# A Mamba-and-transformer block on one core: diagonals built in the projection stage, half of the clip shared, skip term and gate applied in the scan stage

## The edit

- Projections: GpSimd also builds the diagonals (128x816 bf16, 32 of them), and they are stored in DRAM in place of bt. They are loaded in the scan stage, 12 transfers beside the 12 of each half turn's ut; the 12 loads of bt a turn are gone.
- Scan: for half of the 64 strips the decay is made in two ScalarE passes, Relu(x+10) and then, chunk by chunk, Exp(x-10). VectorE clips only the other half.
- Scan: the PSUM copy becomes D\*x+y in two smaller instructions, and GpSimd multiplies by silu(z) in four 128x256 products a turn. Both inputs are loaded once a turn into one buffer each.
- Back to tokens: only y is loaded; the skip term and the gate are gone.

```diff
+            def diagonals(i, b):
+                pool.wait_ge(b_lo, i * B + b + 1)
+                for a in range(SUB):
+                    pool.tensor_tensor(dg[b][:, a], mask[:].unsqueeze(1).broadcast_to([P, 3 * NS, W1]), ...)
...
-EXPS_AT = [0, 0, 6, 5, 5, 6, 5, 5, 6, 5, 5, 6, 5, 5, 0, 0]
+DECAYS_AT = [0, 0, 4, 4, 4, 6, 5, 5, 6, 5, 5, 6, 5, 5, 4, 0]
+FLOOR_AT = {14: (16,), 15: (17, 18, 19, 20), 0: (5, 6, 7, 8), 1: (9, 10, 11, 12), 2: (13,), 3: (14,), 4: (15,)}
+NFL = 2 * NS
...
+            def load_u(k, v):
+                for j, (part, other) in enumerate(KCUT):
                     for b in range(B):
+                        sp.dma_start(diag[v][j * CH:(j + 1) * CH, :, b, :],
+                                     scr["dg"][other, b, bass.ds(k * TB + v * (TB // 2), TB // 2), :]
+                                     .rearrange("(c t) n -> t c n", t=CH)).then_inc(in_u[v], 16)
                         sp.dma_start(ut[v][j * CH:(j + 1) * CH, :, b, :], ...
...
             def turn(k, u, m, first, last):
                 if more(k, 2):
                     sp.wait_ge(exp_done, (k + 1) * NSTR)
                     load_d(k + 2, u)
                 if more(k, 1):
                     sp.wait_ge(fed, k * NH2 + NC_)
                     load_u(k + 1, 0)
                     sp.wait_ge(c_done, k * NH2 + NC_)
                     load_c(k + 1, 0)
                 if not first:
                     sp.wait_ge(y_out, 4 * k)
+                    load_x(k)
+                    sp.wait_ge(gated, MI * k)
+                    load_z(k)
                     store(k - 1, 1 - u)
-                if more(k, 2):
-                    sp.wait_ge(diag_done, (k + 1) * NH2)
-                    load_b(k + 2, u)
                 if more(k, 1):
                     sp.wait_ge(fed, (k + 1) * NH2)
                     load_u(k + 1, 1)
                     sp.wait_ge(c_done, (k + 1) * NH2)
                     load_c(k + 1, 1)
...
             load_d(1, 1)
-            load_b(1, 1)
             for b in range(B):
                 sp.dma_start(c_end[:, b], ...).then_inc(end_in, 16)
+            for name, tile in (("xc", x_end), ("zs", z_end)):
+                sp.dma_start(tile[:]..., scr[name][:, :, :, L:L + CH]...).then_inc(end_in, 16)
+            sp.dma_start(skip[:], w["skip"]).then_inc(end_in, 16)
+            load_x(0)
+            load_z(0)
...
@@ vector, scan stage
             def outputs(k, u, m, half, q):
+                dve.wait_ge(in_x, 16 * (k + 1))
...
-                dve.tensor_copy(ys[u][:, 2 * q:2 * q + 2, :, half * 64:half * 64 + 64], ...)
+                for d in range(2):
+                    last = dve.scalar_tensor_tensor(ys[u][:, 2 * q + d, :, now], xg[:, 2 * q + d, :, now],
+                                                    skip[:, 2 * q + d:2 * q + d + 1], src[:, d, :, now], ALU.mult, ALU.add)
...
-                own = ring_v[:, u * NC_ + h // 2, h % 2, :, 1:]
+                own = ring_v[:, u * NC_ + h // 2, h % 2, NFL:, 1:]
                 dve.tensor_scalar(own, own, DA_MIN, None, ALU.max).then_inc(clip_done, 1)
...
             dve.sem_inc(head_done, 2)
+            dve.wait_ge(end_in, 16 * (B + 3))
             for q in range(2):
                 dve.memset(ring_v[:, q * NC_:(q + 1) * NC_, :, :, 0], 0.0).then_inc(zero_done, 1)
...
@@ gpsimd, scan stage
                     pool.tensor_tensor(g, g, own, ALU.mult).then_inc(c_done, 1)
-                    if h + 3 < NH2:
-                        diagonal(k, u, m, h + 3)
-                    elif not last:
-                        diagonal(k + 1, 1 - u, m + u, h + 3 - NH2)
+                    if h >= NH2 - MI and not first:
+                        gate(k - 1, 1 - u, h - (NH2 - MI))
...
@@ back to tokens
-                    for name, tile, late in (("ys", yt[b], 1), ("xc", yx[b], 0), ("zs", yz[b], 0)):
-                        sp.dma_start(tile[:], scr[name][:, :, b, bass.ds(i * BLK + late, BLK)])
+                    sp.dma_start(yt[b][:], scr["ys"][:, :, b, bass.ds(i * BLK + 1, BLK)]).then_inc(y_in[b], 16)
```

More of the change, by code:

```diff
@@ L170, in projections @@
     b_rest = sb("pj_b_rest", [P, SUB, NS])
+    dg = [sb(f"pj_dg{b}", [P, SUB, 3 * NS, W1], BF16) for b in range(B)]
+    mask = sb("pj_mask", [P, W1], BF16)
+    zero = sb("pj_zero", [P, MI, CH])
     ps_x = [ps(f"pj_ps_x{j}", [P, BLK]) for j in range(2)]
@@ L209, in turn @@
                 rests(i, 0)
+                for b in range(B):
+                    diagonals(i, b)
+            pool.wait_ge(late_weights, 16 * len(late_loads))
             turn(0, True)
@@ L250, in turn @@
                 store_ut(i, 0)
+                for b in range(B):
+                    sp.wait_ge(dg_done, (i * B + b + 1) * SUB)
+                    for part in range(3):
+                        sp.dma_start(scr["dg"][part, b, bass.ds(i * BLK, BLK), :].rearrange("(a p) n -> p a n", p=P),
+                                     dg[b][:, :, part * NS:(part + 1) * NS, :].rearrange("p a n w -> p a (n w)"))\
+                          .then_inc(bc_stored[b], 16)
             for tile, src in loads:
@@ L255, in _ @@
                 sp.dma_start(tile[:], src).then_inc(late_weights, 16)
+            sp.wait_ge(zeroed, 2 * B + 1)
             for b in range(B):
-                sp.dma_start(scr["ct"][b, :, 0:CH], ident[2 * NS:3 * NS, 0:CH]).then_inc(ct_first, 16)
+                sp.dma_start(scr["ct"][b, :, 0:CH], ident[2 * NS:3 * NS, 0:CH]).then_inc(first_in, 16)
+                for name in ("xc", "zs"):
+                    sp.dma_start(scr[name][:, :, b, 0:CH], zero[:]).then_inc(first_in, 16)
             turn(0, True)
@@ L332, in _ @@
         def _(dve):
+            dve.memset(zero[:], 0.0).then_inc(zeroed, 1)
             for b in range(B):
@@ L512, in selective_scan @@
     ss, lg = ([sb(f"sc_{n}{b}", [P, MI]) for b in range(B)] for n in ("ss", "lg"))
+    xg, zg = sb("sc_xg", [P, MI, B, TB]), sb("sc_zg", [P, MI, B, TB])
+    skip = sb("sc_skip", [P, MI])
+    x_end, z_end = sb("sc_x_end", [P, MI, B, CH]), sb("sc_z_end", [P, MI, B, CH])
     c_end = sb("sc_c_end", [P, B, NS, CH])
     h_end = sb("sc_h_end", [P, B, MI, NS])
-    y_end = sb("sc_y_end", [P, MI, B])
+    y_end, g_end = sb("sc_y_end", [P, MI, B]), sb("sc_g_end", [P, MI, B])
     inp = [ps(f"sc_inp{b}", [P, 3 * BLK]) for b in range(B)]
@@ L521, in selective_scan @@
     consts, a_done, cleared, zero_done = (sem(f"sc_{n}") for n in "consts a cleared zeroed".split())
-    in_d, in_b = ([sem(f"sc_in_{n}{q}") for q in range(2)] for n in "db")
+    in_d = [sem(f"sc_in_d{q}") for q in range(2)]
     in_u, in_c = ([sem(f"sc_in_{n}{q}") for q in range(2)] for n in "uc")
-    diag_done, fed, scan_done, head_done = (sem(f"sc_{n}") for n in "diag fed scan head".split())
+    fed, scan_done, head_done = (sem(f"sc_{n}") for n in "fed scan head".split())
     sq_done, ss_done, lg_done, scl_done = (sem(f"sc_{n}") for n in "sq ss lg scl".split())
-    exp_done, clip_done, c_done, y_mm, y_out = (sem(f"sc_{n}") for n in "exp clip cmul y_mm y_out".split())
+    exp_done, floor_done, clip_done, c_done, y_mm, y_out = (
+        sem(f"sc_{n}") for n in "exp floor clip cmul y_mm y_out".split())
+    in_x, in_z, gated = (sem(f"sc_{n}") for n in "in_x in_z gated".split())
     stored = [sem(f"sc_stored{q}") for q in range(2)]
     end_in, end_head, end_mul, end_mm, end_out = (sem(f"sc_end_{n}") for n in "in head mul mm out".split())
-    IN_U, IN_B = 6 * B * 16, 6 * B * 16
+    IN_U = 2 * 6 * B * 16
     def turns(eng, turn):
@@ L695, in decays, with floors @@
                             act.wait_ge(y_mm, (k - 2) * 8 + 4 + d + 1)
-                    act.activation(ring_v[:, u * NC_:(u + 1) * NC_, :, x, 1:],
-                                   dl[u][:, d].rearrange("p b (c t) -> p c b t", t=CH), ACT.Exp,
-                                   scale=decay[:, x:x + 1]).then_inc(exp_done, 1)
+                    out = ring_v[:, u * NC_:(u + 1) * NC_, :, x, 1:]
+                    step = dl[u][:, d].rearrange("p b (c t) -> p c b t", t=CH)
+                    if x < NFL:
+                        act.activation(out, step, ACT.Relu, scale=decay[:, x:x + 1], bias=ten[:]).then_inc(exp_done, 1)
+                    else:
+                        act.activation(out, step, ACT.Exp, scale=decay[:, x:x + 1]).then_inc(exp_done, 1)
+            def floors(k, u, h):
+                if h == 0:
+                    act.wait_ge(exp_done, k * NSTR + NFL)
+                own = ring_v[:, u * NC_ + h // 2, h % 2, 0:NFL, 1:]
+                act.activation(own, own, ACT.Exp, bias=minus_ten[:]).then_inc(floor_done, 1)
             def turn(k, u, m, first, last):
@@ L707, in turn @@
                     act.activation(sq[b][:], ring_v[:, u * NC_ + h // 2, b, :, CH], ACT.Square).then_inc(sq_done, 1)
-                    done = sum(EXPS_AT[:h])
+                    done = sum(DECAYS_AT[:h])
                     if not last:
-                        decays(k + 1, 1 - u, m + u, done, done + min(1, EXPS_AT[h]), first)
```

(87 more changed lines are left out.)

82 lines of the change are left out of this document (34 added, 48 removed).

## The computation

```python
delta = jnp.clip(jax.nn.softplus(xc @ dt_proj_w.T + dt_proj_b), 0.0001, 10.0)
A = -jnp.exp(A_log)
...
def step(h, inp):
    d_t, B_t, C_t, x_t, flag = inp
    dA = jnp.exp(jnp.clip(d_t[..., None] * A, -10.0, 0.0))
    dBx = d_t[..., None] * B_t[:, None, :] * x_t[..., None]
    h = dA * h + dBx
    ...
    y_t = jnp.sum(C_t[:, None, :] * h, axis=-1) + D * x_t
    return (h, y_t)
...
y = y * jax.nn.silu(z)
out = y @ out_proj_w.T + out_proj_b
```

## Where the time went without the edit

| | |
|---|---|
| profiled execution, its time / its span | 3486.39 us / 3484.7 us |
| scan stage, first load issued (decay) | 405.85 us |
| first clip on VectorE / first scan | 436.98 us / 438.2 us |
| last scan of 256 starts | 1366.8 us |
| busy in 600 to 1200 us: VectorE, TensorE, GpSimd, ScalarE | 597.66, 453.57, 486.77, 398.47 us |
| TensorE clock granted in that stretch, DMA share | 0.93, 0.49 |
| y stored, last piece of the scan stage | 1386.6 us |
| output product (L890), first and last matmul start | 1419.2, 1527.3 us |
| DMA share in 1400 to 1450 and 1450 to 1500 us | 0.85, 0.68 |
| the output product's wait for the gate (L902), 8 times | 68.1 us |

### One profiled run, no edit

One profiled execution on the slowest core, in us unless ns is written; L12 is line 12 of the kernel. 1 busy time (PEld: TensorE's weight loads), 2 busy tenths in 40 slices (PEclk: granted clock), 3 DMA queues, 4 the chain that ended last, 5 costly groups with the idle time before them and its releaser, 6 DMA issues. The chain is left out here.

```text
span 3484.7 us, 50911 instructions
## 1 busy us (share of the span) xinstructions
PE 2553.6 (73%) x14867; PEld 1517.7 (44%) x14955; DVE 2246.1 (64%) x3649; ACT 1620.4 (47%) x3281; POOL 1364.5 (39%) x1064
## 2 busy tenths in 40 slices
PE   6888347777777777435753999899899997438994
PEld 3333136776676677333320333333333332435662
DVE  6555289999999997264444777677677772431222
ACT  3333557666767661122210566566566666301220
POOL 0111168888888885552550121221221222240003
PEclk9999669999999999767875999999999998758997
DMA  3333345454545442721333010110110100341013
GB/s 123 111 110 110 89 73 87 82 85 79 85 82 85 79 79 42 263 84 67 111 103 91 9 33 25 55 33 25 55 33 25 54 5 5 111 160 39 32 33 109
DMA packets 362446, 258.07 MB, mean 74 GB/s; under 512 B 196288, under 2 KB 317504, under 8 KB 361376
## 3 DMA queue, kind: packets, MB, share of 16 engines
q1 hardware_dynamic: 353424, 238.74, 27.2%
q0 software_dynamic: 8848, 17.18, 1.6%
HBM read 166.32 MB, written 89.53 MB: 73 GB/s over the span
## 5 line engine op out<-in xcount | busy, mean ns | idle before, releaser
L1458 DVE TENSOR_REDUCE at_pmx<-at_p 128x1 f32<-128x512 f32 (+3 forms) x1280 | 725.4, 607 | 300.7 <-PE at_p L1314 148.9
L1437 ACT ACTIVATE at_p<-at_p 128x1024 f32<-128x1024 f32 (+3 forms) x640 | 543.7, 893 | 272.0 <-PE at_p L1380 148.0
L821 POOL TENSOR_TENSOR sc_ring<-sc_ring,sc_ct 128x1024 f32<-128x1024 f32 x256 | 560.2, 2188 | 213.8 <-DVE sc_ring L748 212.8
L777 DVE TENSOR_TENSOR_SCAN sc_ring<-sc_ring,sc_inp 128x1088 f32<-128x1088 f32 x256 | 615.7, 2405 | 0.0
L650 PE MATMUL sc_py<-sc_ring,sc_ident 128*128 128x128 f32 x4096 | 559.5, 294 | 3.1 <-POOL sc_ring L821 3.1
L1314 PE MATMUL at_p<-at_k,at_q 96*128 96x512 bf16 (+3 forms) x1280 | 432.0, 366 | 149.5 <-DMA at_v<-scr_v 74.9
L650 PEld LDWEIGHTS sc_py<-sc_ring,sc_ident 128*128 128x128 f32 x4096 | 522.2, 205 | 3.9 <-POOL sc_ring L821 3.3
L696 ACT ACTIVATE sc_ring<-sc_dl,sc_decay 128x256 f32<-128x256 f32 x1024 | 446.1, 499 | 24.4 <-DMA sc_dl<-scr_dl 18.6
L634 PE MATMUL sc_inp<-sc_diag,sc_ut 96*128 96x272 bf16 (+4 forms) x1536 | 183.2, 257 | 293.4 <-POOL sc_diag L806 219.5
L1294 POOL TENSOR_TENSOR at_first<-at_ob,at_rec 128x512 f32<-128x512 f32 x32 | 40.7, 1271 | 816.1 <-ACT at_rec L1420 816.1
L1314 PEld LDWEIGHTS at_p<-at_k,at_q 96*128 96x128 bf16 x1280 | 115.7, 97 | 541.6 <-DVE at_pmx L1458 418.3
(11 more groups left out here) (229 smaller groups left out, 3606.6 us busy)
## 6 DMA issues: line engine op xcount, KB each, us to landing
sc_ct<-scr_ct SPq DMA_DIRECT2D x64, 512.0 KB, 17.2
sc_ut<-scr_ut SPq DMA_DIRECT2D x384, 64.0 KB, 3.3
scr_ut<-pj_ut SPq DMA_DIRECT2D x24, 512.0 KB, 4.0
scr_zs<-pj_zs SPq DMA_DIRECT2D x8, 1024.0 KB, 4.5
scr_xc<-pj_xc SPq DMA_DIRECT2D x8, 1024.0 KB, 5.0
scr_dl<-pj_dl SPq DMA_DIRECT2D x8, 1024.0 KB, 4.5
sc_dl<-scr_dl SPq DMA_DIRECT2D x16, 512.0 KB, 20.6
scr_ys<-sc_ys SPq DMA_DIRECT2D x16, 512.0 KB, 17.8
```

Of the source, the lines that this page charges most:

```text
L777: dve.tensor_tensor_scan(flat, flat, inp[b][:, 0:WS], 0.0, ALU.mult, ALU.add).then_inc(scan_done, 1)
L821: pool.tensor_tensor(g, g, own, ALU.mult).then_inc(c_done, 1)
L1437: act.activation(pt[n % 2][:, 2 * s:2 * s + 2, dk * P:], p2[s][:, :, dk * P:], ACT.Exp, scale=float(HD) ** -0.5).then_inc(e_done, 1)
L1458: dve.tensor_reduce(pmx[:, qb % 2, a, j, kc:kc + 1], p1[j % 2][:, 0:width], AX.X, ALU.max)\
```

## Forecast, written ahead of the run

VectorE was taken to bound the scan stage, with the DMA queue's late x standing against its gain. The sum was 3483 + 250 + 35 + 10 - 50, about 3728 us, taken as 3720, with 8 chances in 10 for 3570 to 3800.

## Measured

Slower: a run takes 13.9% more time than it did.

The kernel became slower: 3966.35 us in the median of 4 runs (3957.67 to 3970.66) against 3482.74 us before, a ratio of 1.1387 with a 95% interval of 1.1366 to 1.1409. The profiled execution took 3970.66 us, its span is 3969.0 us.

What follows compares the result with a forecast made beforehand.

Steps and rivals of the forecast that it cites:

- Main cause: Scan stage: VectorE waits at step 13 for x, landing at 47 us of the turn where step 13 is due at 41.
- the order of the chain: Scan-stage queue: last gate, then z, y, 24 small transfers, ct, dl, 24 more, then ct and x, then steps 13 to 15.
- The size of the chain: Scan-stage DMA queue: 76 us a turn, about 19 more than before, in 13 turns: 250 us more.
- dl behind ct: Scan-stage DMA queue: dl is held about 9 us behind ct in a turn.
- Order or volume: Scan-stage DMA queue: x may be issued only at step 8, behind two ct loads, and lands too late.
- The start: Start of scan stage: VectorE's first memset waits for loads behind c_end, issued at 465, first scan before at 438: 35 us more.
- The projections: End of the projections: the diagonals cost some 10 us.
- VectorE's step: Scan stage: VectorE alone would need 3.2 us a step where it took 3.57, 90 us less in all.
- Back to tokens: Back to tokens: loses two thirds of its y, xc and z traffic and the gate, 50 us less.

## Review

### Why the direction was right and the size was not

- **Main cause.** VectorE must have this turn's x (the block of xc for the skip term) at step 13, and x is issued behind dl, 48 small transfers and two pairs of ct loads, a chain that begins only with the last gate of the turn before. VectorE stood 464.4 us waiting for x, in 15 waits, and the stretch from first to last scan grew by 424.4 us. With x issued as soon as its buffer was free, and nothing else changed, the time fell from 3966 to 3736 us (3483 before the change) and the wait from 464.4 to 64.5 us; with x and z not loaded in the turns at all it fell to 3634 us. This was forecast, down to the order of the chain.
- **The size of the chain.** This is the step that failed. Of the 484.3 us more, 424.4 lie between first and last scan, where the forecast had 250. It had summed the queue's work in a turn to 76 us, 19 more than before, for 13 turns. The number of turns was right: the 13 from the third to the fifteenth take 89.7 us in the mean (84.9 to 95.7) against 57.5 before, which is 419 us, and the other three together take 186 us against 181. What was too small is the sum. Term by term in one turn: z, y and the first 24 small transfers 14.6 us (14 forecast), ct 5.3 (5), dl 13.1 (9), the next 24 17.3 (13), ct to x on VectorE 23.8 (22), steps 13 to 15 and gates 15.1 (13). No term was shorter than forecast, and 8.4 of the 13.2 us lie in two: dl behind ct, whose issue took 7.3 to 11.9 us before and 11.9 to 12.9 in this and seven other turns (in five more the same time passed just ahead of it), and the first small transfer after it, still held for 4.5 us, which the forecast put at nothing. It had taken each duration from the kernel before. Why these two grew stays open. For x, what the queue carries is a part of it: with the diagonals' transfers left out its issue behind ct fell from 11.1 to 9.3 us in the median. For dl it is not enough: with x, z and diagonals all left out, dl behind ct still took 11.4 to 12.8 us, though in 900 to 1300 us no more was moved than before (80 against 82 GB/s). The DMA engines were busy for 0.56 of that stretch against 0.49, so the same bytes took longer, and no run shows why. Beside this step the start and the projections were forecast 43 and 26 us short.
- **Order or volume.** The forecast put the loss down to where x stands in the queue. It is that and what the queue carries. With x first, GpSimd's wait for ct was 388 us and a turn still 70 us; with the diagonals' transfers left out and x where the change put it, 74; with x, z and diagonals all left out, 57 (first to last scan over all steps, by which it is 85 in the change and 58 before). The DMA engines' busy share did not rise (0.46 against 0.49), which speaks for the number of transfers and the time the issuer is held, and against bytes; but every run that left out transfers left out their bytes too, so this is not shown.
- **The start.** Forecast at 35 us, measured at 78.2. That the first memset waits for loads behind c_end was right. The 35 us counted the lateness of these loads against the first scan of before, and missed what hangs on the memset in series: the sign of the decay rates, then 28.7 us of decays on ScalarE, then the first clip. Some 18 us came back at once, since the first turn took 52.8 us against 71.0 before. With the wait moved to the end the first scan came 73.3 us earlier, but the first turn took 72.3 us again, as ScalarE waited 19.5 us for the next dl, and 43 us reached the end.
- **The projections.** Forecast at 10 us for the tail, measured at 35.6. The diagonals were counted at the end only. But while they are built VectorE's instructions stretch: 72 of the convolution from 752 to 1056 ns in the mean, 22 us in all; VectorE's whole busy time up to the scan stage rose from 226.0 to 257.9 us. The Trainium skill, page "SBUF — State Buffer", section "Who interferes with whom", says that a VectorE instruction with both inputs in SBUF and GpSimd's reads take turns at one pair of ports, the later one standing still. The trace agrees: the median stayed at 752 ns, and the convolution's instructions that ran beside the diagonals took 1.99 us each, about as long as one of GpSimd's products, 1.94. No run left the diagonals out of the projections, so the share is read from the trace and not shown by an edit.
- **VectorE's step.** Forecast at 3.2 us where it was 3.57, 90 us less in all if the queue allowed it. Between first and last scan, less the waits for x, 888.6 us are left against 928.6: 40 us. The clip itself did fall by 0.46 us as forecast. With x, z and diagonals loaded once only, the turns after the second took 57.9 us, 57.5 before: none of the gain was left. Two things stand against it. A shorter clip no longer hides the way over ScalarE's squares, which now come behind its second passes: VectorE waited 7.0 us for them before, 49.6 in the change, and with the loads out of the way 44.0 with the shared clip and 3.3 with the full one. And a clip that meets a product of GpSimd is stretched: with the loads out of the way the half clip had a median of 0.42 us and a mean of 0.70, a full one 0.69 and 0.97. A full clip had a median of 0.90 us in the kernel before, where GpSimd made the diagonals beside it. The sharing alone, tried with the loads out of the way, was worth 16 us.
- **Back to tokens.** Forecast at 50 us less. From its first load to the last matmul of the output product the stage takes 66.3 us against 130.4, 64 less; but from the start of the last scan to that load 42.3 us pass against 30.1, which the forecast did not have. The two make 51.9 us less, and that this is so near the forecast is luck.

### What to carry to other kernels

When a transfer is added to a queue that is issued in program order, write down everything issued before it in one loop turn and what the first of these waits for; if that is the work which the new transfer feeds, the lateness closes on itself. Durations read beside another order of transfers need not hold in the new one: here their sum was 13 us short in a turn of 89. Moving one load ahead of the bulk was worth 231 us here with no byte less. Moving work to an idle engine is not free if a short instruction that another engine waits for stands behind it: look at what the saved time had been hiding before counting it.

### What the runs showed of the hardware that was not expected

- After two ct loads of 512 KB the issue of the next transfer takes 10.4 to 12.9 us in the change, for dl and x of 512 KB and once for a diagonal of 34 KB (12.6 us), where z with nothing ahead of it takes 0.55 (median). Behind dl the following small transfer is mostly held again, for 3.3 to 5.2 us. In every second turn, where the issuer's loop goes round, 12 to 14 us pass before dl instead, and its own issue takes 0.6 to 0.9. The Trainium skill, page "DMA: Bandwidth & Descriptors", section "Queues, rings and completion order", has descriptors of one ring consumed in ring order; the trace agrees, with x landing 19.2 us after the start of its issue in the median, behind ct, and z, with nothing ahead of it, 4.7 us.
- A half clip of 512 elements took 0.42 us alone and 2.44 us when it met a product of GpSimd. This is from the run with x, silu(z) and the diagonals loaded once, where GpSimd's product is as long as ever, 2.19 us in the median. So a GpSimd that has fallen behind its place in the step slows VectorE as well.
- ScalarE's Relu with a bias tile and a scale tile had a mean of 592 ns where Exp with the scale tile alone, of the same size, had 499. The two differ in the function and in the bias tile, and no run separates these.
